# First-layer weight differences moved from VectorE to GpSimd in a fused edge, mixer and MLP kernel

### What is the reference?

```python
def tok(x, scharr):                      # x: 8 x 3 x 256 x 256
    gray = einsum('bchw,c->bhw', x, GRAY_W)
    return abs(conv(gray, scharr)).sum(axis=1) / 2
def attn(x, ...):                        # on layernorm(h)
    mixed = conv3(layernorm(x) * ln_g + ln_b) + mix_b
    u, g = tanh(mixed @ Wi + bi), sigmoid(mixed @ Wg + bg)
    states = scan(decay * state + (1 - decay) * x_state)
    y = select * states @ Wso + bso
    return x + (g * y + (1.0 - g) * u) @ Wout + bout
def ffn(x, k0, k1, k2, s0, s1, s2):      # k0: 512 x 1024 booleans
    sign = lambda k: where(k, 1.0, -1.0)
    h = concatenate([x, -x], axis=-1)
    h = relu(s0 * h @ sign(k0)) * 2
    h = relu(s1 * h @ sign(k1)) * 2
    return s2 * h @ sign(k2)
h = concatenate([tok(x), txt], axis=1)
h = h + attn(layernorm(h))
h = h + ffn(layernorm(h))
```

### What does the change do?

The four w0 pieces are no longer made by VectorE. GpSimd makes each by two copies from bytes to half precision and one subtraction in half precision, twelve instructions in a row. They stand after the powers of the first norm of the first batch, and ahead of the powers of its second norm.

```diff
+        w0_other = sb("w0_other", [P, NF, HID], F16)
+        w0_halves = sem("w0_halves")
@@ gpsimd
+            def w0_parts(half):
+                part = slice(half * (HID // 2), (half + 1) * (HID // 2))
+                for f in range(NF):
+                    nc.gpsimd.tensor_copy(w0[:, f, part], k0_raw[:, f, part]).then_inc(w0_halves, 1)
+                    nc.gpsimd.tensor_copy(w0_other[:, f, part], k0_raw[:, NF + f, part]).then_inc(w0_halves, 1)
+                    pool.wait_ge(w0_halves, 4 * half + 2 * f + 2)
+                    nc.gpsimd.tensor_tensor(w0[:, f, part], w0[:, f, part], w0_other[:, f, part], ALU.subtract).then_inc(w_ready[0], 1)
...
             nc.gpsimd.tensor_tensor(rs1[:, 0], var1[:, 0], neg_half[:], ALU.pow).then_inc(first_rs, 1)
+            pool.wait_ge(ld_k[0], 16)
+            for half in range(2):
+                w0_parts(half)
             for t in range(NT):
                 pool.wait_ge(first_var2, t + 1)
                 nc.gpsimd.tensor_tensor(rs2[:, t:t + 1], var2[:, t:t + 1], neg_half[:, 0:1], ALU.pow).then_inc(first_rs2, 1)
@@ vector
-            def w0_part(f, half):
-                part = slice(half * (HID // 2), (half + 1) * (HID // 2))
-                V.tensor_tensor(w0[:, f, part], k0_raw[:, f, part], k0_raw[:, NF + f, part], ALU.subtract).then_inc(w_ready[0], 1)
...
-            dve.wait_ge(ld_k[0], 16)
-            w0_part(0, 0)
             for f in range(NF):
                 mix_taps_first(f)
             row_bias_first()
             for t in (1, 2, 0):
                 residual_rows(t)
-            w0_part(1, 0)
             scan_states(0)
-            w0_part(0, 1)
             blend(0)
             norm1_stats_first(1, 2)
             dve.wait_ge(mag_set, 1)
             V.scalar_tensor_tensor(s_all[:, 0:1], s_mag[:, 0:1], 8.0 / H2_SCALE, s_mag[:, 1:2], ALU.mult, ALU.mult).then_inc(s_set, 1)
-            w0_part(1, 1)
             norm2_stats_first(0)
```

### Where does the old version spend its time?

How to read it: one execution, slowest core, us unless ns; L and a number is a source line. 1 busy time by engine, 2 the same in 40 slices (tenths; PEclk the granted TensorE clock), 3 DMA queues, 4 the chain that set the end, 5 groups by cost and what they waited for, 6 DMA issues and landing times.

```text
span 338.4 us, 6023 instructions
## 1 busy us (share of the span) xinstructions
PE 333.1 (98%) x2222; PEld 238.5 (70%) x2222; DVE 269.2 (80%) x596; ACT 155.1 (46%) x272; POOL 29.5 (9%) x49
## 2 busy tenths in 40 slices
PE   8999999999999999999999999999999999999996
PEld 7767675786677866787666866777666875777665
DVE  4888889989997999889998899979998875625222
ACT  4478766158504662158413664057522644034110
POOL 5201010030001100101001100101001100000000
PEclk9999999999999999999999999999999999999999
DMA  7860230002400123001500123001200010001001
GB/s 207 290 163 0 63 104 0 2 1 81 126 2 0 42 64 102 2 1 41 165 0 0 40 62 102 0 0 42 72 2 0 4 39 2 1 0 42 2 0 40
DMA packets 15660, 16.14 MB, mean 48 GB/s; under 512 B 2375, under 2 KB 13859, under 8 KB 15639
## 3 DMA queue, kind: packets, MB, share of 16 engines
q1 hardware_dynamic: 15092, 15.51, 14.6%
q10 hardware_dynamic: 547, 0.35, 0.4%
HBM read 9.96 MB, written 2.73 MB: 37 GB/s over the span
## 4 chain that ended last, share of the span: by engine, by line
PE 94%; DVE 2%; DMA 1%; ACT 1%; issue 0%; SPq 0%; DVEq 0%; ACTq 0%
PE psQ L1308 25%; PE psQ L1309 24%; PE psQ L1366 7%; PE psA L1233 5%; PE psB L1233 5%; PE psB L1301 5%; PE psA L1197 3%; PE psQ L1317 2%; PE psB L1240 2%; PE psQ L1377 2%; PE psQ L1222 2%; PE psA L1291 2%; PE psB L1244 1%; PE psB L1309 1%; PE psB L1308 1%; DMA img<-in_x_dram 1%
## 5 line engine op out<-in xcount | busy, mean ns | idle before, releaser
L1308 PE MATMUL psQ<-r0h,w 128*128 128x333 f16 x512 | 145.8, 304 | 0.0
L1309 PE MATMUL psQ<-r0l,w 128*128 128x333 f16 x512 | 145.7, 304 | 0.0
L538 ACT ACTIVATE r<-psQ 128x666 f16<-128x666 f32 x32 | 23.2, 724 | 104.5 <-PE psQ L1309 104.5
L1308 PEld LDWEIGHTS psQ<-r0h,w 128*128 128x128 f16 x512 | 49.5, 97 | 26.4 <-issue 3.4
L740 DVE SCALAR_TENSOR_TENSOR edge<-gray,taps,edge 128x512 f32<-128x512 f32 x96 | 67.1, 745 | 0.2
L1309 PEld LDWEIGHTS psQ<-r0l,w 128*128 128x128 f16 x512 | 49.5, 97 | 23.1
L958 DVE SCALAR_TENSOR_TENSOR r<-psQ,r 128x666 f16<-128x666 f32 x32 | 27.3, 852 | 31.6 <-ACT r L538 31.6
L1366 PE MATMUL psQ<-w,r 128*128 128x256 f16 x224 | 26.9, 272 | 0.0
L440 POOL TENSOR_TENSOR rs<-var,neg_half 128x3 f32<-128x3 f32 x7 | 8.6, 1235 | 184.2 <-DVE var L933 184.2
L1366 PEld LDWEIGHTS psQ<-w,r 128*128 128x128 f16 x224 | 21.6, 98 | 2.8
L958 DVE SCALAR_TENSOR_TENSOR r0l<-psQ,r0h 128x666 f16<-128x666 f32 x24 | 19.8, 847 | 2.9 <-ACT r0h L538 2.9
(11 more groups left out here) (172 smaller groups left out, 489.7 us busy)
## 6 DMA issues: line engine op xcount, KB each, us to landing
img<-in_x_dram SPq DMA_DIRECT2D x7, 768.0 KB, 5.0
gray<-gray SPq DMA_DIRECT2D x12, 225.8 KB
out_dram<-outb SPq DMA_DIRECT2D x7, 256.0 KB
k_raw<-in_L_ffn_k_dram SPq DMA_DIRECT2D x1, 1024.0 KB, 6.9
w_in<-in_w_pack_dram SPq DMA_DIRECT2D x1, 704.0 KB, 8.3
h<-in_txt_dram SPq DMA_DIRECT2D x8, 77.0 KB
out_dram<-outb SPq DMA_DIRECT2D x7, 77.0 KB
img<-in_x_dram SPq DMA_DIRECT2D x4, 128.0 KB, 3.4
```

Source lines behind the costliest of these rows:

```text
L538: act_fn(dst[:, 2 * q:2 * q + 2, 0:S], src[:, :, 0:S], ACT.Relu).then_inc(done.sem, 1)
L1308: mm(dst, lhs, high[:, k, 0:S], start=first, stop=False)
L1309: return mm(dst, lhs, low[:, k, 0:S], start=False, stop=last)
```

### How long did it take before?

| | |
|---|---|
| median of three runs | 339.61 us |
| profiled execution, its own time | 340.16 us |
| its span in the trace | 338.4 us |
| PE busy | 333.1 us (98%) |
| DVE busy | 269.2 us (80%) |
| ACT busy | 155.1 us (46%) |
| POOL busy | 29.5 us (9%) |
| share of PE in the chain that ended last | 94% |

### Did it help?

Change in run time: +1.6%.

The changed kernel takes 344.95 us (median of 4 runs, 344.59 to 346.05) against 339.77 us for the kernel before in the same series (4 runs, 339.44 to 339.98). The ratio is 1.0157, with a 95% interval of 1.0139 to 1.0175: slower by some 5.2 us. The profiled execution took 346.05 us with a span of 343.7 us; the others had spans of 342.9, 342.3 and 342.4 us. So the profile shows the slowest of the four runs.

What follows compares the result with a forecast made beforehand. TensorE bounds the kernel, so a first-batch delay stays to the end. Collisions of 1.4 to 1.8 us less 0.40 us slack cost 1.0 to 1.4 us: 340.6 us, range 339.3 to 342.7 us; slower 0.56, same 0.36, faster 0.08.

Steps and rivals of the forecast that it cites:

- taking the pieces off VectorE gains nothing: First batch, 17 to 36 us: four VectorE operations, 2.75 us in all, lie off the last-ending chain; gain 0.1 us at most.
- GpSimd would be ready between 26 and 31.5 us, ahead of the second norm's powers: Twelve GpSimd operations from 17.2 us on take 9 to 14 us, ending just ahead of the powers at 32.2 us.
- the rival in which GpSimd needs over 15 us and delays the second norm: GpSimd is late for the second norm's powers and the kernel ends above 342 us; no chance of its own given.
- collisions in the residuals and the scan are the price: Between 21 and 26 us, two-input VectorE operations and GpSimd's work hold each other up, costing 1.0 to 1.4 us net.
- the rival in which GpSimd alone gives way: VectorE is not held up, GpSimd is done before 32.2 us: 339.5 us, not slower; no chance of its own given.
- The collisions: Seven VectorE operations (residuals, scan input, scan, selections) meet GpSimd; four collisions of 0.35 to 0.46 us cost 1.4 to 1.8 us.
- The slack: Selections end at 25.64 us and TensorE takes them at 26.04 us: 0.40 us to subtract from the cost.
- The removed second piece: The second w0 operation taken off VectorE, about 0.69 us long, was said to add nearly nothing to the 0.40 us spare.
- The clock: TensorE's granted clock behind a wait in the first batch: the prediction has no term for it.

### Why the prediction had the collisions right but only a fifth of the loss

**Main cause.** GpSimd's copies and subtractions read SBUF, the operand memory, while VectorE runs operations with two SBUF inputs, and each holds the other up. On VectorE's way to the scan's selections this adds 3.8 us by the trace: 0.89 us on the norm bias (0.15 to 1.04), 1.47 us on the three residuals (1.28 to 2.75), 0.40 us on the scan input, 0.30 us on the scan and 0.70 us on the first selection. TensorE, which needs the selections, then stands for 2.1 us, and behind that its granted clock is 0.50 (1.2 GHz) until past 34 us in the profiled run. With the same twelve GpSimd operations writing to spare tiles and VectorE's work untouched the kernel took 346.0 us; with GpSimd as long busy but only writing, 340.19 us; with TensorE fed through the wait, which kept its clock at 1.00, 342.92 us. The loss of 5.2 us (344.95 less 339.80 us, the median of before beside these runs) so divides into about 2.0 us for the clock (344.95 less 342.92) and 3.1 us that stay with the clock kept up. Of these, 2.65 us lie in the span (340.65 against 338.0 us, medians) and come with the hold-ups. The other 0.5 us lie outside the span, and their cause is open: the three kernels whose twelve GpSimd operations all read SBUF show them, and the others don't.

The page "SBUF — State Buffer" of the Trainium skill, section "SBUF: two separate sides", says that a VectorE operation with two SBUF inputs contends with a GpSimd operation only when that one reads SBUF. The runs agree: 2.75 us for the residuals beside reads, 1.27 us beside memsets.

**That taking the pieces off VectorE gains nothing.** Right as long as nothing holds VectorE up: the pieces stood in idle time or in front of later waits, and the kernel without them on VectorE and with a GpSimd that only writes took 340.19 us, no less than before. Once VectorE was late, the removed second piece did give its time back, as told below.

**That GpSimd would be ready between 26 and 31.5 us, ahead of the second norm's powers.** Right. A copy took 0.60 to 0.89 us and a subtraction 1.15 to 1.56 us; the last ended at 27.6 us, 10.6 us after the first began, and GpSimd then stood idle for 10 us. So the rival in which GpSimd needs over 15 us and delays the second norm fell.

**That collisions in the residuals and the scan are the price.** Right as a mechanism, and the rival in which GpSimd alone gives way fell. But the sum failed in three of its terms.

- *The collisions.* The prediction named seven VectorE operations that could collide and priced four collisions at 0.35 to 0.46 us, 1.4 to 1.8 us in all, from what a short power of GpSimd lost beside VectorE. Those seven lost 2.9 us. What the power lost is how long VectorE held GpSimd; in the other direction a hold lasted up to the end of a GpSimd operation, and these were longer: the norm bias, an operation of 0.15 us, took 1.04 us and ended with a subtraction of 1.15 us. The norm bias was not counted at all; it alone lost 0.89 us. Measured: 3.8 us in place of 1.4 to 1.8 us.
- *The slack.* It was read as 0.40 us, from the end of both selections to TensorE. TensorE starts on the first of the two, which takes 0.50 us: 0.93 us lay between them before. In the changed kernel, where TensorE waits, 0.15 us still lies between, so 0.78 us was slack. The removed second piece also gave its 0.69 us back, which the prediction put at nearly nothing: true as long as the scan input waited for ScalarE, but not once VectorE's queue was late. Another 0.22 us came from an earlier start of the stage and shorter gaps. 3.76 less 0.78, 0.69 and 0.22 is 2.07 us, by which the state products start late.
- *The clock.* It was left out: the prediction took a wait of TensorE as costing its own length. Here a wait of 2.1 us was followed, in the profiled run, by some 6 us of products at half the clock. Four products of the mixer took 2.52 us in the chain where they had taken 1.32. The four state products in front of them took 1.92 us where they had taken 0.76, but not by the clock alone: with the clock at 1.00 they were still 0.43 us longer in the timeline (1.26 against 0.83 us), as the second selection came late. Eight products of a zero tile in the wait kept the clock at 1.00, and the time at 342.92 us, 2.0 us less.

The forecast of 340.6 us was 4.3 us too low, and its upper end of 342.7 us lies just under the 342.92 us that the kernel takes with the clock kept up. When GpSimd made only the first half of the pieces, and its last read ended ahead of the residuals, the kernel took 340.0 us: one hold of 0.9 us on the norm bias, made up for by the removed second piece and the slack.

### What carries over to other kernels?

An idle GpSimd is not free to take work that reads SBUF: look first at which VectorE operations with two SBUF inputs will run beside it, count each of them, however short, at up to the length of one GpSimd operation (here they lost up to 0.94 us each), and move only what ends before the critical ones start. A wait that such a hold-up opens on a busy TensorE must be priced with the clock that may fall behind it, which here cost 2.0 us in the median behind a wait of 2.1 us. Slack in front of a consumer is counted from the first operand that it needs, and a removed operation that stood in slack does give its time back once its queue has become late.

### What did the runs show of the hardware?

- TensorE was busy at 1.00 up to a wait of 2.1 us, and behind it the granted clock was 0.50 until past 34 us. How much is lost this way differs from run to run: one run of the changed kernel had a mean clock of 0.99 (346.05 us) and three 0.995 (344.59 to 345.20 us). The kernel whose twelve GpSimd operations write to spare tiles has a wait of 2.9 us in its trace; the clock there was still 1.00 from 28.8 to 30 us and 0.50 from 32 to 33.5 us, and its four runs took from 343.46 us at a mean clock of 1.00 to 346.69 us at 0.99. One of 19 runs of the kernel before, whose trace has no such wait, also had 0.995 (340.86 us).
- The hold-up works both ways. The same GpSimd copy took 0.61 us beside tap operations and 0.80 to 0.89 us beside the residuals and the scan, the same subtraction 1.15 and 1.56 us. But not every meeting costs: a norm bias of one column, with two SBUF inputs, started 0.07 us after a GpSimd power of 0.85 us and kept its 0.16 us.
- Beside GpSimd memsets one VectorE operation was longer too: a tensor_scalar of 128x3 in float from SBUF to SBUF took 0.55 us where it took 0.16 us before, and ended with the memset. The Trainium skill's page "SBUF — State Buffer", section "Who interferes with whom", says that tensor_scalar can enter a mode with two ports, in which it contends with GpSimd. This one instance agrees with that; it wasn't tried apart, and not every tensor_scalar was held: one of 128x256 took 0.41 us beside a power of GpSimd, in all these kernels.
